# Layer 1's h turned into rows by VectorE's block transposes instead of TensorE's

**Profile.** One profiled execution on the slowest core, in us unless ns is written; L12 is line 12 of the kernel. 1 busy time (PEld: TensorE's weight loads), 2 busy tenths in 40 slices (PEclk: granted clock), 3 DMA queues, 4 the chain that ended last, 5 costly groups with the idle time before them and its releaser, 6 DMA issues.

```text
span 993.4 us, 10482 instructions
## 1 busy us (share of the span) xinstructions
PE 952.5 (96%) x4424; PEld 334.0 (34%) x4424; DVE 202.7 (20%) x298; ACT 79.7 (8%) x125; POOL 74.9 (8%) x86
## 2 busy tenths in 40 slices
PE   5689999999989999999999999999999999999994
PEld 1234434443433443333333333333333333333331
DVE  0013232212112102111111131012310121236366
ACT  1020020002002001000200010000110000212131
POOL 2000000000000000000000000000000000017345
PEclk9999999999999999999999999999999999999997
DMA  9999999999999999999969999999979999999980
GB/s 362 420 421 421 421 420 421 420 422 420 421 421 420 421 421 421 366 416 421 420 250 393 423 421 420 368 409 422 420 325 374 394 422 421 421 421 423 421 352 32
DMA packets 55757, 393.09 MB, mean 396 GB/s; under 512 B 6400, under 2 KB 6432, under 8 KB 8608
## 3 DMA queue, kind: packets, MB, share of 16 engines
q1 hardware_dynamic: 54288, 388.26, 94.8%
q0 software_dynamic: 1424, 4.17, 1.1%
HBM read 390.31 MB, written 2.10 MB: 395 GB/s over the span
## 4 chain that ended last, share of the span: by engine, by line
PE 63%; issue 29%; DMA 5%; POOL 2%; ACT 0%; DVE 0%; POOLq 0%; SPq 0%; DVEq 0%; ACTq 0%
PE shared_acc L853 32%; PE open_acc L853 15%; PE ni_acc L853 3%; PE nh_acc L853 3%; PE r_acc L853 3%; PE z_acc L853 3%; DMA ring<-adj_t 2%; DMA x_keep<-x_pack 2%; PE ni_acc L884 1%; PE z_acc L890 1%; PE r_acc L881 1%; POOL z_gate L773 1%; DMA bias<-biases 1%; PE z_acc L910 0%; PE ni_acc L910 0%
## 5 line engine op out<-in xcount | busy, mean ns | idle before, releaser
L853 PE MATMUL shared_acc<-ring,hr 128*64 128x512 f32 x968 | 382.0, 593 | 0.0
L853 PE MATMUL shared_acc<-ring,xr 128*64 128x512 f32 x776 | 338.5, 592 | 1.1 <-DMA ring<-adj_t 1.1
L853 PE MATMUL open_acc<-ring,xr 128*64 128x512 f32 x896 | 205.2, 598 | 18.5 <-DMA ring<-adj_t 18.5
L853 PEld LDWEIGHTS shared_acc<-ring,xr 128*64 128x64 f32 x776 | 105.7, 137 | 214.8 <-issue 214.2
L853 PEld LDWEIGHTS shared_acc<-ring,hr 128*64 128x64 f32 x968 | 119.3, 137 | 26.1 <-issue 25.7
L853 PEld LDWEIGHTS open_acc<-ring,xr 128*64 128x64 f32 x896 | 71.7, 137 | 141.6 <-issue 141.2
L773 POOL TENSOR_TENSOR z_gate<-z_gate,x_keep 128x512 f32<-128x512 f32 (+1 forms) x9 | 11.4, 1267 | 824.5 <-ACT z_gate L530 824.5
L523 ACT ACTIVATE r_gate<-r_acc,bias_sum 128x512 f32<-128x512 f32 (+1 forms) x17 | 11.7, 687 | 643.9 <-PE r_acc L881 643.9
L853 PE MATMUL open_acc<-held,xr 128*64 128x512 f32 x248 | 55.8, 594 | 4.6 <-DMA held<-adj_t 4.6
L853 PE MATMUL open_acc<-ring,hr 128*64 128x512 f32 x256 | 57.1, 593 | 0.0
L853 PE MATMUL r_acc<-ring,hr 128*64 128x512 f32 x168 | 51.8, 592 | 0.0
(11 more groups left out here) (100 smaller groups left out, 575.6 us busy)
## 6 DMA issues: line engine op xcount, KB each, us to landing
ring<-adj_t SPq DMA_DIRECT2D x337, 1024.0 KB, 16.8
held<-adj_t SPq DMA_DIRECT2D x31, 1024.0 KB, 16.4
xr<-x_rows SPq DMA_DIRECT2D x8, 256.0 KB, 17.8
x_keep<-x_pack POOLq DMA_DIRECT2D x8, 256.0 KB, 6.7
out<-part POOLq DMA_DIRECT2D x7, 256.0 KB, 6.4
out<-part SPq DMA_DIRECT2D x1, 256.0 KB, 2.0
part<-wih_t POOLq DMA_DIRECT2D x2, 48.0 KB, 5.9
w_gate<-whh_t POOLq DMA_DIRECT2D x2, 48.0 KB, 6.2
```

Of the source, the lines that this page charges most:

```text
L853: done = pe.matmul(pairs[pair][h][own(to), :], (hr if by_h else xr)[:, u.chunk, j, :], tile_of(u, t, h), start=(u.n, at) in sum_begins, st ...
```

**Old kernel.**

| what | value |
|---|---|
| time, median of 3 runs | 993.72 us (993.35 to 994.35) |
| profiled execution: its own time, its span | 995.16 us, 993.4 us |
| TensorE matmul busy | 952.5 us (96%), 4424 instructions |
| VectorE busy | 202.7 us (20%), 298 instructions |
| ScalarE busy | 79.7 us (8%) |
| read from HBM | 390.31 MB |
| waits of TensorE for `hr` (matmul into ni_acc) | 1.4 us, 2 times |
| waits of TensorE for a ring transfer, 340 to 880 us | 0.5 us, once |
| TensorE's transposes into ni_acc | 36, median 284 ns |

**Reference program.**

```python
def ggc(x, adj, W, wih, whh, bih, bhh):
    m = adj @ (x @ W)
    gi = m @ wih.T + bih
    gh = x @ whh.T + bhh
    i_r, i_z, i_n = jnp.split(gi, 3, axis=-1)
    h_r, h_z, h_n = jnp.split(gh, 3, axis=-1)
    r = sigmoid(i_r + h_r)
    z = sigmoid(i_z + h_z)
    n = tanh(i_n + r * h_n)
    return (1.0 - z) * n + z * x

h = relu(ggc(x, adj, W1, wih1, whh1, bih1, bhh1))
y = relu(ggc(h, adj, W2, wih2, whh2, bih2, bhh2))
out = layernorm(x + y)          # x: 8192 x 64, adj: 8192 x 8192
```

**Modification.** For layer 1, the step TURN (TensorE transposes into `ni_acc`) and the step KEEP (ScalarE's copy to `hr`) are gone. A new VectorE step SPREAD transposes `h_keep` in blocks of 32 x 32 straight into `hr`: sixteen instructions for a whole row block, eight for a half one, each of 32 partitions x 128 elements. The bank pair n is free for a new sum once the pre-activation has been read (`pre_ready`), and the gates no longer wait for `hr_ready`. Layer 2's turn through `z_acc` stays; its counters are renumbered. The scheduler gets 3.4 for SPREAD in place of 0.75 and 0.65.

```diff
-LENGTH = dict(..., RELU=0.65, KEEP=0.65,
+LENGTH = dict(..., RELU=0.65, SPREAD=3.4,
...
         if l1:
             add("RELU", row, (("MIX", i),), *one("RELU"))
-            add("TURN", row, (("RELU", i),), *one("TURN"))
-            add("KEEP", row, (("TURN", i),), *one("KEEP"))
+            add("SPREAD", row, (("RELU", i),), *one("SPREAD"))
...
-            def keep_rows(row):
-                act.wait_ge(h_turned, row.index + 1)
-                tiles = slice(JH * row.halves[0], JH * row.halves[-1] + JH)
-                act.activation(hr[:, row.q, tiles, :], by_row(turned_bank(row))[:, tiles, :], ACT.Copy).then_inc(hr_ready, 1)
...
+            def spread_rows(row):
+
+                dve.wait_ge(h_ready, row.index + 1)
+                for h in row.halves:
+                    tiles = slice(JH * h, JH * h + JH)
+                    for at in range(0, P, 32):
+                        for d in range(0, D, 32):
+                            done = dve.transpose(hr[at:at + 32, row.q, tiles, d:d + 32],
+                                                 h_keep[h * D + d:h * D + d + 32, row.q, JH * at:JH * (at + 32)]
+                                                 .rearrange("f (p j) -> f j p", j=JH))
+                done.then_inc(hr_ready, 1)
...
                 if pair == "n" and made:
-                    pe.wait_ge(hr_ready, made)
+                    pe.wait_ge(pre_ready, made)
...
                 if i:
-                    pe.wait_ge(hr_ready, min(i, N1))
                     pe.wait_ge(pre_ready, i)
...
             def turn(row):
-                if row.index == 0:
+                if turned[0] == 0:
                     pe.wait_ge(ident_ready, 1)
-                if row.layer:
-                    pe.wait_ge(new_ready, row.index + 1)
-                    pe.wait_ge(z_gate_ready, gated[0])
-                    pe.wait_ge(z_less_ready, gated[0])
-                    if row.index > N1:
-                        pe.wait_ge(h_taken, row.index - N1)
                 else:
-                    pe.wait_ge(h_ready, row.index + 1)
-                at = lanes(row)
-                source = (fresh[at, :] if row.layer else h_keep[at, row.q, :]).rearrange("f (p j) -> f j p", j=JH)
+                    pe.wait_ge(h_taken, turned[0])
+                pe.wait_ge(new_ready, row.index + 1)
+                pe.wait_ge(z_gate_ready, gated[0])
+                pe.wait_ge(z_less_ready, gated[0])
+                source = fresh[:, :].rearrange("f (p j) -> f j p", j=JH)
```

More of the change, by code:

```diff
@@ L48 @@
 PASSES, LOAD, X_LOAD, LANDING, HANDOVER = 0.43, 2.49, 0.8, 2.0, 0.08
-LENGTH = dict(ODD=1.2, SAVE=1.3, V=1.3, SIG_R=0.7, SIG_Z=1.4, TANH=0.75, RELU=0.65, KEEP=0.65,
+LENGTH = dict(ODD=1.2, SAVE=1.3, V=1.3, SIG_R=0.7, SIG_Z=1.4, TANH=0.75, RELU=0.65, SPREAD=3.4,
               FLUSH=2.9, CLOSE=2.9, OPEN=1.4, SUM=1.4, PRE=1.5, MIX=1.45, NORM=1.4, VAR=0.9, LAST=4.6,
               NEXT_X=0.8, KEEP_V=1.3, CENTER=2.5, ROOT=4.0, GATES=2.85, TURN=0.75)
-ENGINE = dict(GATES="PE", TURN="PE", ODD="ACT", V="ACT", SIG_R="ACT", SIG_Z="ACT", TANH="ACT", RELU="ACT", KEEP="ACT",
+ENGINE = dict(GATES="PE", TURN="PE", ODD="ACT", V="ACT", SIG_R="ACT", SIG_Z="ACT", TANH="ACT", RELU="ACT", SPREAD="DVE",
               SAVE="DVE", FLUSH="DVE", CLOSE="DVE", OPEN="DVE", SUM="DVE", PRE="DVE", MIX="DVE", NORM="DVE",
@@ L210, in order_steps @@
         flushed = [(("FLUSH", g.index),) for g in groups if l1 and g.pair in ("rz", "n") and g.last < row.end]
-        add("GATES", row, (summed,), (("V", i),), *flushed, *one("SIG_Z"), *one("PRE"), *one("GATES"),
-            *([(("KEEP", min(i, N1) - 1),)] if i else []))
+        add("GATES", row, (summed,), (("V", i),), *flushed, *one("SIG_Z"), *one("PRE"), *one("GATES"))
         add("SIG_R", row, (("GATES", i), -1.85), *one("PRE"), *one("SIG_R"))
@@ L239, in order_steps @@
         if u.kind in "SHEL":
-            first.append((("KEEP", h_count(u.chunk, u.tiles) - 1),))
+            first.append((("SPREAD", h_count(u.chunk, u.tiles) - 1),))
         made = [row.index for row in rows if row.layer == 0 and row.end <= u.n]
@@ L251, in order_steps @@
             if pair == "n":
-                first += [(("KEEP", i),) for i in made]
+                first += [(("PRE", i),) for i in made]
         needs["unit", u.n] = first
@@ L288, in can_go @@
             at = max(at, end[on[0]] + HANDOVER + (on[1] if len(on) > 1 else 0.0))
-        if step[0] == "GATES" and turned > N1:
-            if ("NORM", turned - 1) not in end:
-                return None
-            at = max(at, end["NORM", turned - 1] - 2.5)
-        if step[0] == "TURN" and rows[step[1]].layer:
+        if step[0] == "GATES" and turned:
+            if ("NORM", N1 + turned - 1) not in end:
+                return None
+            at = max(at, end["NORM", N1 + turned - 1] - 2.5)
+        if step[0] == "TURN":
             if ("SIG_Z", gated - 1) not in end:
@@ L433, in v_of @@
             return h_keep[lanes(row), row.q, :] if row.layer else x_keep[lanes(row), :]
-        def turned_bank(row):
-            return z_acc if row.layer else ni_acc
         def summed(row):
@@ L564, in _ @@
                     relus(what)
-                if step == "KEEP":
-                    keep_rows(what)
         @block.vector
@@ L690, in mix @@
                 if row.index > N1:
-                    dve.wait_ge(h_turned, row.index)
+                    dve.wait_ge(h_turned, row.index - N1)
                 dve.tensor_tensor(fresh[at, :], new[at, :], z_gate[at, :], ALU.add).then_inc(new_ready, 1)
+            def spread_rows(row):
[8 more added lines that the diff above has]
+                done.then_inc(hr_ready, 1)
             def norm(row):
                 n = row.index - N1
-                dve.wait_ge(h_turned, row.index + 1)
-                dve.scalar_tensor_tensor(out=summed(row), in0=by_row(turned_bank(row)), scalar=0.0, in1=xr[:, row.q, :, :],
+                dve.wait_ge(h_turned, n + 1)
+                dve.scalar_tensor_tensor(out=summed(row), in0=by_row(z_acc), scalar=0.0, in1=xr[:, row.q, :, :],
                                          op0=ALU.max, op1=ALU.add).then_inc(h_taken, 1)
@@ L733, in _ @@
                     mix(what)
+                if step == "SPREAD":
+                    spread_rows(what)
                 if step == "NORM":
@@ L886, in gates @@
                 done.then_inc(gates_ready, 1)
-                if turned[0] > N1:
-                    pe.wait_ge(h_taken, turned[0] - N1)
+                if turned[0]:
+                    pe.wait_ge(h_taken, turned[0])
                 for h in row.halves:
@@ L894, in turn @@
             def turn(row):
-                if row.index == 0:
+                if turned[0] == 0:
                     pe.wait_ge(ident_ready, 1)
-                if row.layer:
-                    pe.wait_ge(new_ready, row.index + 1)
-                    pe.wait_ge(z_gate_ready, gated[0])
-                    pe.wait_ge(z_less_ready, gated[0])
-                    if row.index > N1:
-                        pe.wait_ge(h_taken, row.index - N1)
-                else:
-                    pe.wait_ge(h_ready, row.index + 1)
-                at = lanes(row)
-                source = (fresh[at, :] if row.layer else h_keep[at, row.q, :]).rearrange("f (p j) -> f j p", j=JH)
-                halves = slice(row.halves[0], row.halves[-1] + 1)
-                rows_of = turned_bank(row)[:, :].rearrange("p (h j d) -> p h j d", h=2, d=D)
+                else:
+                    pe.wait_ge(h_taken, turned[0])
+                pe.wait_ge(new_ready, row.index + 1)
+                pe.wait_ge(z_gate_ready, gated[0])
+                pe.wait_ge(z_less_ready, gated[0])
+                source = fresh[:, :].rearrange("f (p j) -> f j p", j=JH)
+                rows_of = z_acc[:, :].rearrange("p (h j d) -> p h j d", h=2, d=D)
                 for j in range(JH):
-                    done = pe.transpose(rows_of[:, halves, j, :], source[:, j, :], ident[at, at])
+                    done = pe.transpose(rows_of[:, :, j, :], source[:, j, :], ident[:, :])
                 done.then_inc(h_turned, 1)
```

**Predicted.** The prediction took transfers to bound the early part and TensorE the later part. Its terms, 4.1 + 1, were summed as about 5.2 us off 993.7, giving 988.5 us, range 985.8 to 991.6 us.

**Effect.** The kernel needs nearly the same time, 0.38% less.

The changed kernel takes 990.65 us (median, 989.21 to 991.11) against 993.72 us; the ratio is 0.9962 (95% interval 0.9952 to 0.9972), that is 2.8 to 4.8 us less. The profiled executions differ by 4.5 us in their spans (993.4 and 988.9 us), or 995.16 and 990.65 us by their own times.

What follows compares the result with a forecast made beforehand.

Steps and rivals of the forecast that it cites:

- The early part is bound by transfers, so the first three turns save nothing: Up to about 240 us: transfers set the pace, so removing the first three rows' turns from TensorE should save nothing.
- From 315 us on each turn saves 0.68 us, 4.1 us for six: Layer 1 from 315 us on: each removed turn saves its 0.68 us gap in TensorE's chain, 4.1 us for six.
- All six count alike, the last one too: Layer 1's six rows from 315 us on: every removed turn was counted at the same 0.68 us.
- VectorE's sixteen transposes take 3 to 4 us, so the wait for hr ends: about 1 us: Row at 315 us: hr comes sooner, ending TensorE's 0.9 us wait; with a little idle weight loading, about 1 us.
- TensorE might wait at six rows for banks whose flush the transposes hold back: Strongest way to end slower: about 1.5 us of waiting at each of six rows, giving 998.6 us; chance of slower 0.05.

**Why the prediction was right, and which terms were mis-sized.**

The main cause of the gain: layer 1's last six turns (a turn is the four TensorE transposes of one row step) no longer take TensorE's time, about 0.8 us each, in the part of the kernel where TensorE sets the pace. With the turns put back on TensorE, unread, and everything else of the change kept, the kernel took 994.67 us beside 994.66 us for the kernel before, timed in the same rounds; with the last six steps alone changed it had the whole gain (ratio 0.9950, interval 0.9937 to 0.9962). The ruler named below is the start of ScalarE's r sigmoid in each row step, compared with that of the kernel before; a step's gain is what the next start has come nearer.

- *The early part is bound by transfers, so the first three turns save nothing.* Right. With the first three steps alone changed the ratio was 1.0001 (0.9992 to 1.0010). From 125 to 300 us the transfers run at 421 GB/s in both kernels, and TensorE is idle for 4.41 us in the changed kernel where it was for 3.32: what it saved there it waited.
- *From 315 us on each turn saves 0.68 us, 4.1 us for six.* The place was right and the size low. The gap that a turn leaves in the chain is 0.68 us, but it also cuts a run of overlapping products in two: around the last turn 24 + 24 products took 5.15 + 5.30 us, the same 48 in one run 10.32 us. A turn is 0.81 us by that, and the three steps of the ruler that hold a turn alone gained 0.83 us each.
- *All six count alike, the last one too.* The last did not. After it, TensorE waited 0.37 us for a transfer at 875 us, where it had not waited before, and the step gained 0.25 us in place of 0.8. From 812 to 887 us the transfers run at 421 GB/s in both kernels, as fast as anywhere, so a faster TensorE catches up with them. With the first three steps left as they were, TensorE met no such wait and the same step gained 0.77 us: this loss differs by some tenths from one trace to the next.
- *VectorE's sixteen transposes take 3 to 4 us, so the wait for hr ends: about 1 us.* This step failed. They took 6.69 us, 404 ns each, because the estimate scaled a 0.69 us operation by its elements. `hr` came 0.69 us sooner by the two traces, TensorE still waited 0.51 us for it at the fourth row (0.86 before), and the row gained 1.17 us in all. With one copy of 0.43 us in place of the transposes it gained 1.90 us: 0.83 for the turn and 1.07 for the wait (the 1.07 is also what the row gained with the turns put back, where `hr` was waited for nowhere). So about 0.7 us of the forecast was lost to the transposes.
- *TensorE might wait at six rows for banks whose flush the transposes hold back.* Not seen: the changed kernel's trace has no wait of TensorE for a bank, and the steps that hold a turn alone gain 0.83 us each, with transposes of 6.69 us as with a copy of 0.43.

The sum by the ruler is 1.17 + 0.83 + 1.02 + 0.83 + 0.83 + 0.25 = 4.93 us; the 1.02 belongs to a step in which TensorE also waited for a transfer, 0.5 us before and 0.3 after. That is close to the 5.2 us forecast (its two terms, 4.1 and 1, make 5.1), but by luck, since the errors cancel: turns too cheap, the wait and the last turn too generous. The timed runs show less: 990.65 us is 2.2 us above the 988.5 us forecast, and the gain is 3.1 us by medians and 2.8 to 4.8 us by the interval, which leaves the 5.2 us out. The profiled execution before, at 995.16 us, is 1.4 us above its kernel's median, while the changed one is at its median, so this pair of traces shows more than the runs; how much of that is the scatter of the last row (below) was not settled.

On the cost of the transposes, the Trainium skill's "VectorE: DVE Perf Modes", section "The three transpose paths", gives VectorE 311 ns and TensorE 390 ns for 128x128 in bf16. No run here has a bf16 transpose, and in 32-bit the order is the other way round: VectorE needs sixteen instructions of 404 ns, 6.69 us of its own time, for what cost TensorE about 0.8 us, and it still paid, because VectorE had that time free (it was busy 20% of the span before).

In the kernel with copies in place of the transposes, a copy of 512 elements per lane took 428 ns and one of 256 took 288 ns (the last number before the idle time):

```profile
L567 DVE TENSOR_SCALAR hr<-h_keep 128x512 f32<-128x512 f32 x7 | 3.0, 428 | 4.2 <-ACT h_keep L540 4.2
L567 DVE TENSOR_SCALAR hr<-h_keep 64x256 f32<-64x256 f32 x4 | 1.2, 288 | 1.4 <-ACT h_keep L540 1.4
```

So 428 - 2 x 140 = 148 ns would be fixed (an estimate from these two). If the same part is fixed in other operations too, a transpose of 128 elements has 404 - 148 = 256 ns left, 2 ns per element, where the two-operand sum of 512 elements has (690 - 148) / 512 = 1.06. The Trainium skill's "Vector Engine (DVE) Microarchitecture Reference", section "The reshape front-end and per-opcode configuration", says that the transpose is pipelined to sustain one element per cycle per lane. If the sum's 1.06 ns is one element per cycle, this trace does not agree for 32-bit elements read four apart, by about two times. This is an estimate: no run has a transpose of another length, so its own fixed part is not measured, and whether the stride or the element's width is the reason no run here shows either.

**What to carry to other kernels.**

When one engine sets the pace, price a small job in its queue by the whole stretch with and without it, not by the gap that it leaves, and count only those of its uses that lie where that engine, and not a transfer, ends the wait. Moving the job to an engine with idle time can pay even where that engine needs eight times as long, as long as nobody soon waits for the result. Put the old work back, unread, as the test: it tells the occupied time from every side effect of the move in one run.

**What the runs showed of the hardware.**

Block transposes on VectorE cost about as much per instruction as a copy of four times the elements per lane: 404 ns for 32 x 128 beside 428 ns for a copy of 128 x 512.

TensorE's clock sometimes falls in the last row. After an idle stretch of 2.14 us TensorE does the last gates; in five of the seven traces, before and changed among them, the granted clock there is 0.50 to 0.54 over three microseconds, that is mostly the level of 1.2 GHz, and in two it stays at 1.00, 2.4 GHz. The stretch of three microseconds that holds these gates (columns as above), in the changed kernel and in the one with only the first three steps changed:

```profile
971.05:974.05 3.00, 3.00 (x12) 0.31 (x8) 0.69 (x1) 0.69 (x1) 2.02 (x3) 0.51 0.18 67
```

```profile
975.82:978.82 3.00, 2.48 (x15) 0.41 (x12) 2.11 (x3) 1.16 (x2) 2.02 (x3) 1.00 0.18 67
```

From the start of the first layer-2 step's sigmoid to the end of the span the low clock took 993.4 - 882.59 = 110.81 us in the kernel before and 988.9 - 877.94 = 110.96 in the changed one; at the full clock, with only the first three steps changed, it was 992.0 - 882.72 = 109.28. The work in this stretch is the same in all of them, so the clock alone can move a time by 1.5 us, a third of the ruler's gain; the ruler, which ends before it, does not see it. What decides between the two levels the runs do not show.
